# The start of a two-layer block: where value bias, normalisation and modulation are done around the first attention tiles

**Profiler page.** The page is one execution under the profiler, slowest core; times in us unless marked ns, Lnnn a source line. Parts: engine busy times, 40 slices in busy tenths (PEclk is TensorE's granted clock), DMA queues, the critical chain, the costliest instruction groups (busy, mean ns, idle before and its releaser), DMA issues.

```text
span 364.8 us, 5628 instructions
## 1 busy us (share of the span) xinstructions
PE 340.1 (93%) x1985; PEld 240.8 (66%) x1985; DVE 282.3 (77%) x628; ACT 227.4 (62%) x321; POOL 63.5 (17%) x105
## 2 busy tenths in 40 slices
PE   0899899999999789988989999999999999999996
PEld 0667586788777223473567777777777779876555
DVE  3758968768875456588999999899989998638763
ACT  1244344254341656666799888888888889556462
POOL 3380101001001000071122200422242223001000
PEclk9989999999999999999999999999999999999999
DMA  5600000011100152200000000000000000000102
GB/s 172 169 3 2 0 3 1 2 29 31 29 0 2 29 116 65 51 1 0 0 2 3 0 0 0 0 0 2 0 0 0 0 0 2 0 3 0 31 29 57
DMA packets 12020, 7.58 MB, mean 21 GB/s; under 512 B 4440, under 2 KB 10336, under 8 KB 12000
## 3 DMA queue, kind: packets, MB, share of 16 engines
q1 hardware_dynamic: 11280, 7.25, 7.8%
q10 hardware_dynamic: 720, 0.07, 0.1%
HBM read 3.12 MB, written 1.05 MB: 11 GB/s over the span
## 4 chain that ended last, share of the span: by engine, by line
PE 84%; ACT 7%; DVE 6%; DMA 1%; issue 1%; POOL 0%; ACTq 0%
PE b L1548 15%; PE sc L1528 13%; PE b L1333 8%; PE turn L1539 7%; PE sc L1308 7%; PE sc L1588 3%; PE sc L1374 3%; PE turn L1605 2%; PE b L1605 2%; PE turn L1320 2%; PE turn L1281 2%; PE b L1320 2%; PE turn L1381 2%; PE turn L1386 1%; PE b L1588 1%; ACT probs L707 1%
## 5 line engine op out<-in xcount | busy, mean ns | idle before, releaser
L1548 PE MATMUL b<-v,pT 128*128 128x128 f32 x512 | 62.5, 275 | 0.0
L1548 PEld LDWEIGHTS b<-v,pT 128*128 128x128 f32 x512 | 59.8, 192 | 0.6 <-issue 0.5
L1073 DVE TENSOR_SCALAR band<-scores 128x2048 uint8<-128x2048 f32 (+1 forms) x51 | 56.9, 1170 | 0.9 <-ACT scores L668 0.9
L1528 PE MATMUL sc<-ybuf,qbuf 128*128 128x512 f32 x120 | 54.0, 593 | 0.0
L668 ACT ACTIVATE scores<-sc 128x1024 f32<-128x1024 f32 x32 | 32.7, 1027 | 17.4 <-PE sc L1528 14.5
L1333 PE MATMUL b<-v,pT 128*128 128x128 f32 x272 | 36.3, 280 | 1.9 <-DVE pT L921 1.9
L718 ACT ACTIVATE pT<-turn 128x1024 f32<-128x1024 f32 x32 | 32.8, 1025 | 6.0 <-PE turn L1539 6.0
L1333 PEld LDWEIGHTS b<-v,pT 128*128 128x128 f32 x272 | 32.8, 192 | 5.5 <-DVE pT L921 3.1
L1528 PEld LDWEIGHTS sc<-ybuf,qbuf 128*128 128x128 f32 x120 | 21.8, 191 | 22.0 <-issue 22.0
L1539 PEld LDWEIGHTS turn<-ident,probs 128*128 128x128 f32 x256 | 29.4, 141 | 9.8 <-issue 7.9
L1539 PE MATMUL turn<-ident,probs 128*128 128x128 f32 x256 | 33.3, 273 | 1.4 <-ACT pT L718 1.2
(11 more groups left out here) (271 smaller groups left out, 580.0 us busy)
## 6 DMA issues: line engine op xcount, KB each, us to landing
qT<-ybuf SPq DMA_DIRECT2D x24, 128.0 KB, 2.3
xres<-in_L_attn_x SPq DMA_DIRECT2D x4, 256.0 KB, 7.8
out<-xres SPq DMA_DIRECT2D x4, 256.0 KB, 2.3
wmod<-in_L_wmod SPq DMA_DIRECT2D x2, 192.0 KB, 5.7
wmod<-in_L_wmod SPq DMA_DIRECT2D x1, 384.0 KB, 7.8
wfc_raw<-in_L_ffn_w_fc SPq DMA_DIRECT2D x4, 64.0 KB
wpr_raw<-in_L_ffn_w_proj SPq DMA_DIRECT2D x1, 256.0 KB
wqkv<-in_L_attn_W_qkv SPq DMA_DIRECT2D x1, 192.0 KB, 4.2
```

Of the source, the lines that this page charges most:

```text
L1073: last = nc.vector.tensor_scalar(steps8[:, k, a:b], scores[:, u, a:b], BAND_EDGES[k] / SCALE1, float(BAND_FLIPS[k]), ALU.is_ge, ALU.mult)
L1528: last = mm(bank[c], qbuf[:, u, :], kT[:, c * C:(c + 1) * C], start=True, stop=True)
L1548: last = mm(bank[6 + u][:, 0:P], pT[:, k // TPC, k % TPC, :], v[:, k, :], start=(k == 0), stop=(k == T - 1))
```

**Starting point.**

| what | before |
|---|---|
| median of 3 executions | 365.98 us |
| the profiled execution's own time | 367.07 us |
| its span | 364.8 us |
| PE busy in the span | 340.1 us (93%) |
| DVE busy | 282.3 us (77%) |
| ACT busy | 227.4 us (62%) |
| POOL busy | 63.5 us (17%) |
| first score product starts at | 19.44 us |

**Task.**

```python
mod = (_silu(L0_c) @ L0_wmod).reshape(L0_c.shape[0], 6, 1, -1)
sa, ca, ga, sb, cb, gb = (mod[:, 0], mod[:, 1], mod[:, 2], mod[:, 3], mod[:, 4], mod[:, 5])
ga = (2 * (ga >= 0) - 1) * jnp.maximum(jnp.abs(ga), 0.25)
h = _layernorm(x, axis=-1) * (1 + ca) + sa
Q = jnp.einsum('bsd,kd->bsk', h, Wq) + bq
K = jnp.einsum('bsd,kd->bsk', h, Wk) + bk
V = jnp.einsum('bsd,od->bso', h, Wv) + bv
attn = jnp.einsum('bqk,bsk->bqs', Q, K) * scale
attn = jnp.where(causal[None, :, :], attn, -jnp.inf)
x = x + ga * jnp.einsum('bqs,bso->bqo', jax.nn.softmax(attn, axis=-1), V)
```

**Modification.** The value bias is brought in as one row, spread over the partitions by a TensorE product with a row of ones, and added by VectorE as it fetches v from PSUM; GpSimd's four additions to the residual go. VectorE makes silu ahead of the first `ln_norm`, does the stats of group 1 before the gate, and normalises groups 1 to 3 between tiles (group 1 after the first row maxima, groups 2 and 3 in tiles 1 and 3). TensorE starts with 14 products of the identity with itself that nobody reads, then turns the weights, then makes the modulation; 3 and 2 more such products follow. The rest of the modulation stands ahead of the first scores, and the first v product behind them. The scores of tiles 2 and 3 go ahead of the loop.

```diff
 (sync engine: the same loads in the same order)
-        bv_row = sb("bv_row", [P, P])
+        bv_row = sb("bv_row", [1, P])
 # GpSimd
-            pool.wait_ge(bias_row_ready, 1)
-            pool.wait_ge(norm_ready, G)
-            for g in range(G):
-                pool.tensor_tensor(xres[:, g * TPC:(g + 1) * TPC, :], xres[:, g * TPC:(g + 1) * TPC, :],
-                                   add0_row[:, :].unsqueeze(1).to_broadcast([P, TPC, P]),
-                                   ALU.add).then_inc(res_biased, 1)
+            pool.memset(attended[:, :, :], 0.0).then_inc(attended_free, 1)
 # ScalarE
-            for j in range(4):
+            for j in range(3):
                 fetch_side(j)
+            act.wait_ge(mod_psum, 2)
+            nc.scalar.activation(mod_raw[:, :], bank[MOD_BANK][:, 0:2 * P + len(REST)], ACT.Copy).then_inc(mod_fetched, 1)
...
             exp_tile(0)
             exp_tile(1)
             fetch_side(4)
 # VectorE
             ln_stats(0, 0)
-            ln_norm(0, 0)
...
             last.then_inc(silu_ready, 1)
+            ln_norm(0, 0)
...
+            dve.wait_ge(ld_x[1], 16)
+            ln_stats(1, 1)
             dve.wait_ge(w0T_ready, 1)
...
-            for g in range(1, G):
-                dve.wait_ge(ld_x[g], 16)
-                ln_stats(g, g)
-            nc.vector.tensor_tensor(add0_row[:, :], bv_row[:, :], gate_row[:, 0, :], ALU.mult)\
+            nc.vector.tensor_tensor(add0_row[:, :], bank[2][:, P:2 * P], gate_row[:, 0, :], ALU.mult)\
               .then_inc(bias_row_ready, 1)
-            for g in range(1, G):
-                ln_norm(g, g)
+            def fetch_value(g):
+                dve.wait_ge(side_psum, 4 * g + 4)
+                dve.wait_ge(bias_row_ready, 1)
+                nc.vector.tensor_tensor(v[:, g * TPC:(g + 1) * TPC, :],
+                                        side_bank(4 * g + 3).rearrange("p (t e) -> p t e", t=TPC),
+                                        add0_row[:, :].unsqueeze(1).to_broadcast([P, TPC, P]),
+                                        ALU.add).then_inc(v0_ready, 1)
...
             row_max(0)
             row_max(1)
+            ln_norm(1, 1)
+            fetch_value(0)
             for i in range(T):
...
+                j = side_at(i)
+                if j is not None and is_value(j):
+                    fetch_value(j // 4)
...
-                if i == 1:
+                if i in (0, 2):
+                    dve.wait_ge(ld_x[2 + i // 2], 16)
+                    ln_stats(2 + i // 2, 2 + i // 2)
+                if i in (1, 3):
+                    ln_norm(2 + i // 2, 2 + i // 2)
+                if i == 4:
                     other_modulation()
-                if i == 2:
+                if i == 5:
                     other_gates()
-                if i == 3:
+                if i == 6:
                     net_weights()
 # TensorE
-            pe.wait_ge(silu_ready, 1)
-            pe.wait_ge(ld_wmod[0], 16)
-            mod_column(bank[1][:, 0:1], 0, 0)
-            mod_column(bank[1][:, 1:2], 0, 1)
-            mod_row(bank[2][:, 0:P], 0, 2).then_inc(mod_psum, 1)
+            def stay_warm(b, n):
+                for _ in range(n):
+                    mm(bank[b][:, 0:P], ident[:, :], ident[:, :], start=True, stop=True)
+
             pe.wait_ge(ident_ready, 1)
+            stay_warm(3, 14)
             pe.wait_ge(ld_attn0, 48)
             for n in range(3):
                 last = tr(bank[0][:, n * P:(n + 1) * P], wqkv0_raw[:, n, :], ident[:, :])
             last.then_inc(w0T_psum, 1)
+            pe.wait_ge(ld_bias0, 48)
+            mm(bank[2][:, P:2 * P], ones[0:1, :], bv_row[:, :], start=True, stop=True)
+            pe.wait_ge(silu_ready, 1)
+            pe.wait_ge(ld_wmod[0], 16)
+            mod_row(bank[2][:, 0:P], 0, 2)
+            mod_column(bank[1][:, 0:1], 0, 0)
+            mod_column(bank[1][:, 1:2], 0, 1).then_inc(mod_psum, 1)
+            stay_warm(3, 3)
...
             side_job(0)
+            pe.wait_ge(ld_wmod[1], 16)
+            for k, (n, j) in enumerate(REST[:3]):
+                mod_column(bank[MOD_BANK][:, 2 * P + k:2 * P + k + 1], n, j)
+            stay_warm(3, 2)
             pe.wait_ge(w0T_ready, 1)
             pe.wait_ge(side_ready, 1)
             side_job(1)
             side_job(2)
-            pe.wait_ge(mod_ready, 2)
-            side_job(3)
...
-            pe.wait_ge(side_ready, 4)
+            mod_rest()
+            pe.wait_ge(side_ready, 3)
             pe.wait_ge(causal_ready, 1)
+            pe.wait_ge(mod_ready, 2)
             score_chunks(0)
             score_chunks(1)
-            side_job(4)
-            mod_rest()
+            side_job(3)
+            pe.wait_ge(bias_row_ready, 1)
+            score_chunks(2)
+            pe.wait_ge(mod_fetched, 1)
+            score_chunks(3)
             for i in range(T):
                 n = nchunks(i)
                 for c in range(min(2, n)):
                     transpose_probs(i, c)
-                if i < SIDE_STEPS:
-                    side_job(5 + i)
+                if i == 0:
+                    side_job(4)
+                if side_at(i) is not None:
+                    side_job(side_at(i))
                 for j in tiles_ahead(i):
-                    score_chunks(j)
+                    if j >= TPC:
+                        score_chunks(j)
...
+                if i == 0:
+                    side_job(5)
```

More of the change, by code:

```diff
@@ L83, in build @@
         wmod = sb("wmod", [P, 2, 6 * P])
-        mod_raw = sb("mod_raw", [P, 3, P])
+        mod_raw = sb("mod_raw", [P, 2 * P + 7])
         modc = sb("modc", [P, 2, 6])
@@ L252, in build @@
         kv_ready = sem("kv_ready")
-        res_biased = sem("res_biased")
+        v0_ready = sem("v0_ready")
+        attended_free = sem("attended_free")
         score_psum = sem("score_psum")
@@ L348, in tiles_ahead, with side_at, is_value, fetched_ahead @@
             return [i + 1] if 2 * TPC <= i + 1 < T else []
-        SIDE_STEPS = QKV_JOBS + G - 1 - 5
+        FETCHED0 = 3 * G
+        MOD_BANK = 3
+        def side_at(i):
+            j = i + 5
+            return j if i > 0 and j < QKV_JOBS + G - 1 else None
+        def is_value(j):
+            return j < QKV_JOBS and j % 4 == 3
+        def fetched_ahead(j):
+            return sum(1 for m in range(j) if not is_value(m))
         def side_bank(j):
@@ L369, in _ @@
             for g in range(1, G):
+                if g == 2:
+                    sp.dma_start(wmod[:, 0, 3 * P:6 * P], wmod0[:, 3 * P:6 * P]).then_inc(ld_wmod[1], 16)
+                    sp.dma_start(wmod[:, 1, :], wmod1).then_inc(ld_wmod[2], 16)
                 sp.dma_start(xres[:, g * TPC:(g + 1) * TPC, :],
                              x_t[:, g * TPC:(g + 1) * TPC, :]).then_inc(ld_x[g], 16)
-                if g == 1:
-                    sp.dma_start(wmod[:, 0, 3 * P:6 * P], wmod0[:, 3 * P:6 * P]).then_inc(ld_wmod[1], 16)
-                    sp.dma_start(wmod[:, 1, :], wmod1).then_inc(ld_wmod[2], 16)
             sp.dma_start(wqkv1[:, :, :], W_qkv.rearrange("d (n e) -> d n e", n=3)).then_inc(ld_l1, 16)
@@ L404, in _ @@
             for n in range(G):
-                sp.wait_ge(side_ready, QKV_JOBS + n + 1)
+                sp.wait_ge(side_ready, FETCHED0 + n + 1)
                 swap_halves(0, n)
@@ L497, in last_rstd @@
                 pool.tensor_tensor(rstd[:, s], veps[:, s], neghalf[:, :], ALU.pow).then_inc(rstd_ready, 1)
-                pool.tensor_copy(xres[:, bass.ds(g * TPC, TPC), :], attended[:, :, :]).then_inc(res_biased, 1)
+                pool.tensor_copy(xres[:, bass.ds(g * TPC, TPC), :], attended[:, :, :]).then_inc(attended_free, 1)
             pool.wait_ge(kv_ready, 1)
@@ L534, in _ @@
             act.dma_start(bqk0[:, 1:2], col(bk)).then_inc(ld_bias0, 16)
-            act.dma_start(bv_row[:, :], bv.partition_broadcast(P)).then_inc(ld_bias0, 16)
+            act.dma_start(bv_row[:, :], bv.rearrange("(a p) -> a p", a=1)).then_inc(ld_bias0, 16)
             act.wait_ge(ident_ready, 1)
@@ L557, in fetch_side @@
                     ins = affine(hT, g, src, 0, 0, 1)
-                elif what == 3:
-                    ins = nc.scalar.activation(v[:, g * TPC:(g + 1) * TPC, :],
-                                               src.rearrange("p (t e) -> p t e", t=TPC), ACT.Copy)
                 elif what == 1:
@@ L586, in _ @@
             fetch_side(4)
-            act.wait_ge(mod_psum, 2)
-            nc.scalar.activation(mod_raw[:, :, :], bank[7][:, 0:3 * P].rearrange("p (n e) -> p n e", n=3), ACT.Copy)\
-              .then_inc(mod_fetched, 1)
             for i in range(T - 1):
-                if i == 6:
+                j = side_at(i)
+                if j is not None and j >= QKV_JOBS:
                     act.wait_ge(mod_ready, 3)
-                if i < SIDE_STEPS:
-                    fetch_side(5 + i)
-                for j in tiles_ahead(i):
-                    exp_tile(j)
+                if j is not None and not is_value(j):
```

(45 more changed lines are left out.)

**Outcome.** Change in run time: -0.98%.

The change made the kernel faster by one per cent: ratio to before 0.9902, 95% interval 0.9875 to 0.9929, from 20 executions of each (medians 364.67 and 368.1 us, lowest 361.9 and 365.37 us). On 365.98 us that is 3.6 us less (365.98 x 0.0098). Every ratio here compares fast executions with fast executions of the kernel before that ran beside them, as some are slow at a lower clock.

A forecast was written before the change was run, and what follows sets the result against it. The prediction took TensorE, gapless from 50 us, as the bound, so reaching that stretch earlier counts. Gains of 4.1 and 3.0 us less 2.5 given back made 4.6 us: 366.0 becomes 361.4 us, range 358.2 to 364.6.

The forecast's parts named there:

- only the way to the gapless stretch counts: TensorE is gapless from 50 us (49.99 of 50 us busy), so only reaching that stretch earlier counts; later VectorE additions hide.
- The first score near 15.3 us: Kernel head: group 0's affine stays near 12.4 us, then q, k and evictions; first score from 19.44, 4.1 us gained.
- the wait for Wv is the new limit and keeps the weights near 10.56 us: Kernel head: weights go ahead of modulation but wait for Wv, turned before only at 10.56 us; modulation and group 0 follow.
- moving the rest of the modulation takes its whole time from between the tiles: First tiles: moving this work ahead takes 1.79 + 1.20 = 3.0 us of TensorE from between the tiles.
- 2.5 us are given back, by VectorE: Tiles 0 to 5: VectorE gets norms, statistics and value additions and becomes the limit; loss put at 2.5 us.
- The norms: Three VectorE norms, 4.13 us ahead of its first row maximum before, fall inside tiles 0 to 5 after the change.
- The feared fall of the clock: Strongest opposite case: clock falls waiting for Wv, modulation at half speed, score near 18 us; about 367 us.
- The sum of 4.6 us: Whole kernel: 4.1 us at the first score + 3.0 us of modulation - 2.5 us given back = 4.6 us gained.
- the give-back term: Tiles 0 to 5: the 2.5 us loss forecast from VectorE's added norms, statistics and value additions.

The follow-up runs named there:

- a kernel with unchanged tiles: The kernel after with the value bias loaded as before, as 128 copies of its row (64 KB) on ScalarE's queue; ratio to before 0.9918 (0.9855 to 0.9981).

**Why the prediction was right in its time and not in all its steps.**

The main cause of the outcome: TensorE reaches its gapless stretch about 4 us sooner (the scores of attention tile 8 start at 46.60 us instead of 50.72), because the first score starts at 14.88 us instead of 19.44; and this takes both the new order and a high clock. With the identity products removed more than half of the gain is gone (ratio to before 0.998, 0.993 to 1.003, instead of 0.990; lowest time 363.86 us, between 361.9 after and 365.4 before), and with 14 such products put ahead of the old order there is none (1.001, 0.996 to 1.006).

- **That only the way to the gapless stretch counts** was right in the main. The lead is 4.12 us at the scores of tile 8, still 3.68 us at 120 us into the kernel, and 20 executions of each kernel differ by 3.6 us. The stretch was not quite gapless any more: small waits behind tile 8 took the 0.44 us.
- **The first score near 15.3 us** was right in size, 14.88 us, but partly by luck. The forecast had ScalarE's scaling of group 0 near 12.4 us and the first score 2.9 us behind it. The scaling started at 10.91 us, and the score 3.97 us behind that: two misses of 1.5 and 1.1 us that cancel. The q and k products did fall from about 0.95 to 0.51 us a 512-column pass. The Trainium skill, "TensorE: Matmul & The Clock Gate", section "What's actually happening", says that the throttled state is the default and that activity releases it. By that rule the trace agrees: the products without anything ahead of them ran at half rate, those behind 14 identity products did not.
- **That the wait for Wv is the new limit and keeps the weights near 10.56 us** was wrong. In the kernel before, the weights stood at 10.56 us behind the modulation, which had waited for silu until 9.12 us; Wv, slowed by the value bias loaded as 128 copies (64 KB), had landed at about 9.9 us (7.2 us after its issue). With the bias as one row Wv landed 3.4 us after its issue, at about 6.1 us, and the limit was the identity products' own end at 8.09 us. With the wide load put back alone into the changed kernel Wv took 5.2 us. The Trainium skill, "DMA: Bandwidth & Descriptors", section "Issuing engines are not separate DMA queues", says that loads started by different engines run on the same 16 DMA engines and interleave. The trace agrees: a load on ScalarE's queue delayed one on SyncE's.
- **That moving the rest of the modulation takes its whole time from between the tiles** was right in kind. With 1.31 us of it put back behind the first scores alone, the way from the first score to tile 8 grew by 1.9 us, the 1.31 us in full and 0.6 us at one wait that a kernel with unchanged tiles showed too, and the ratio to before rose to 0.996. The 3.0 us put on it were somewhat large: they add two busy times that overlap; the work held TensorE from 20.81 to 23.45 us, 2.64 us, part of it at half clock. Its price ahead of the first score was left out, but was small: 0.3 us, for most of it fits beside ScalarE's fetch of k.
- **That 2.5 us are given back, by VectorE** is the term whose size was off, and not all of it is VectorE's. By the forecast's own sum, 4.56 us of lead at the first score and 3.0 us of moved work make 7.6 us, and 4.1 were left at tile 8: about 3.4 us given back. Counted more closely it is about 4.1 us (an estimate): the moved work was 2.64 us, and the rest of TensorE's work had run at half clock (granted 0.50) from 23.45 to 25.50 us in the old kernel, which cost it 1.0 us and was to be had too (4.56 + 2.64 + 1.0 - 4.1). Of this, 0.95 us is TensorE's product for v of group 0, which left the head and now stands behind the first scores. Another 1.8 us is TensorE's idle time up to tile 8, which grew from 1.56 to 3.32 us: the waits for VectorE's copies from 1.5 to 2.0 us, and new waits for ScalarE's hidden state and q of group 1 (0.4 and 0.6 us) and for VectorE's v (0.4 us). The remaining 1.4 us or so were not isolated; a part may be the price of stopping itself, as TensorE stops seven times instead of twice, and four transposes with a stop of 0.35 us behind them took 0.95 us to the next product instead of 0.43. That VectorE's queue is the limit there is shown: with its second modulation, gates and small network's weights moved from tiles 4 to 6 to tiles 8 to 10, tile 8 came 1.85 us sooner after the first score. The ratio of that kernel, 0.984 (0.978 to 0.990), does not stand clear of 0.990.
- **The norms**, which stood ahead of the first maximum (21.39 us before, 15.44 after), are a smaller part than their 4.1 us suggest: with them put back ahead of the maxima alone, tile 8 came only 0.6 us later after the first score, and the ratio was 0.994 (0.989 to 0.998; lowest time 1.3 us above that of the changed kernel). What VectorE leaves out of the head it has to do in the tiles, where from 25.85 us to tile 8 it is busy 19.85 of 20.75 us.
- **The feared fall of the clock** in the wait for Wv did not come in any profile; with the wide load TensorE waited 1.02 us for Wv and its clock held. It did come in the old order with identity products ahead, where TensorE stood 1.73 us waiting for silu and then had little to do: the granted clock fell to 0.50, and q and k again took 0.95 us a pass.

The sum of 4.6 us against 3.6 measured thus missed by the give-back term: the first score brought 0.5 us more than forecast, but 0.9 us more were given back up to tile 8, and 0.4 us behind it. Left open: how the ratio splits between the parts to better than about 0.5%, since the intervals of these runs are that wide; whether fewer identity products, which keep the weights waiting from about 6.1 to 7.9 us, would do; and what the removal of GpSimd's additions and the scores of tiles 2 and 3 ahead of the loop bring alone, which no run tested.

**What to carry to other kernels.**

Before work is moved out of a serial head into the tiles behind it, add up the busy time that the receiving engine then has up to the point where the other engine becomes gapless; if it comes near the length of the stretch, the move is paid back, and work that nobody needs yet should go beyond that point. In these runs products that raise the matrix engine's clock paid in the order where useful products followed at once (0.990 with them, 0.998 without) and not in the order where the engine then stood waiting (1.001): try both together and each alone. A row that is broadcast by its load can delay a load on another queue, here by 1.8 us. And read a gain from more than one profile: a wait that no edit had touched moved one stretch by 0.6 us.

**What the runs showed of the hardware.**

- The same 14 identity products (28 passes from 1.83 us) took 6.26, 5.43, 5.16, 5.10, 5.08 and 5.01 us in six kernels' profiles: six later passes of the same kind took 0.91 us, so the moment from which passes are quick differs, and the whole head shifts by up to 1.2 us with it. A place in a profile is better read from the first score than from the span's start.
- In the one profile of the kernel without identity products TensorE was busy without a gap from 6.20 us to 24 us, and its passes still ran at about half rate past 22 us (two score passes of 512 columns in 1.75 us at 22.05 us), while the clock column showed 1.00 there. In the old order with identity products the column showed 0.50 where passes took the same 0.95 us. At the start of a kernel the duration of a pass is the better witness.
- In the kernel before, the granted clock fell to 0.50 from 22.2 to 25.5 us although TensorE had been busy without a gap since 19.44 us; what it had done just before were 14 passes of one column (20.81 to 22.46 us).
- In five of the eight profiles the clock halves for a few microseconds between 118 and 140 us, where TensorE waits for a chain of small products. In the kernel after that cost 1.65 us of lead (3.68 to 2.03), nearly half of what the change brings. The kernel before and two of the variants, with the same work there, did not meet it in their profiles.
- A 128x1 reciprocal on VectorE, 0.16 us in the kernel after, took 0.69 us at the same place in two variants; TensorE's next wait grew from 0.37 to 0.93 us with it. Why is open.
